# One layer half moved into the attention loop, its experts beside the other half's segment attention

## The chip, the cores and the metric
The kernel runs on the 8 cores of one Trainium2 chip; each core computes one 256-token share of one of two sequences and repeats what its share needs of the sequence, with no traffic between cores. The metric is the device time of the slowest core in microseconds (us), the median of several runs. The engines are TensorE (PE: matmuls and transposes; PEld: its weight loads), VectorE (DVE), ScalarE (ACT), GpSimd (POOL) and SyncE (SP, which issues DMAs). Matmuls write PSUM, eight banks of 128 x 512 fp32.

## The reference, cut to what matters
```python
# x: (2, 1024, 128); layer 0, attention: 16 heads of 8, 4 key/value heads, ALiBi bias
attn = softmax(q @ k.T * scale + slopes * rel);  x = (attn @ v) @ Wo
# layer 0, "fft" block: a linear map of the channels (one 128x128 matrix) + bias
y = real(ifft(fft(x) @ w)) + bias
# layer 1, attention in segments of 128 queries, every second key of the segment
qkv = x @ W_qkv;  out = softmax(qs @ ks[::2].T * scale) @ vs[::2];  x = out @ W_out
# layer 1, experts: a router gives each token weights w over 16 experts
q, k, v = sum_e w[:, e] * (x @ proj[e]);  o = softmax(q @ k.T / sqrt(128)) @ v
out = sum_e w[:, e] * (o @ o_proj[e])
```
Residuals and normalisations stand between these blocks. The first attention (1024 x 1024 scores for 16 heads), is by far the largest part.

## The kernel before, in words
Every core works on 8 tiles of 128 tokens, split into two halves of 4 tiles (f or a = 0 and 1, "even" and "odd"). Each engine has a program of its own, written out in order; semaphores tie them together. The order of a queue is therefore the order of the code.

**First attention.** A loop over n = 0..127 takes one unit a turn: 16 jobs (first the 8 head pairs of half 0, n < 64, then those of half 1) of 8 key blocks each. On PE a turn is: two score products `scores(n, 0)` and `scores(n, 1)` (rows 0 to 63 and rows 64 to 127 of the array, 512 columns each); the two products of `maxima(n + 12)`, also one in each row half, which run 12 units ahead and whose row maxima DVE takes; and `outputs0(n - 2)`, eight short products with 32 columns of weights each. ACT takes the exponential of the two scores. Score banks are three (0 to 2), the output bank is 3, the maxima use 4 to 7. From n = 116 on there are no maxima left. There, in banks 4 to 7, half 0 goes through the first steps of what follows (`heads_T`, `att_T`, `project_T0`, `u_products`).

**Layer tail.** For each half: transpose the heads, normalise (DVE `heads0`), transpose back, project, add (`z_sum`), the linear map (`u_products`), squares (ACT), the root (POOL `norm1`), `v_sums`, `v_stats`, the root (POOL `norm2`), `norm2` on DVE, transpose (`x2_T`), q, k and v products of layer 1, and the split of q and k into three bf16 parts (`split_first`, `split_rest`).

**Replication.** The parts are copied by DMA, row by row, into `q_rep` and `k_rep` (12 copies of q and k parts a half, issued by SP and four of them by POOL).

**Segment attention.** For s = 0..3 (two a half): `seg_max` (PE, then DVE), `seg_rows`, `load_mrow` (DMA), `seg_scores` (PE, then ACT), `seg_out`; then for a half `heads1`, `att1_T`, `project1`, `stats3`, `norm3`, `x3_T`, `routing` (PE), and the router on DVE, some 25 tiny instructions from `route_length` to `route_weights`.

**Experts.** For p = 0..3 (pairs of tiles; p = 0 and 1 hold half 0's tiles), e = 0..15, u = 0, 1: `product` is three matmuls of 384 columns (p = 0) or 256 columns (p > 0), into one bank; ACT or DVE scales the bank by the router's weight and adds it up, POOL adds up ACT's share (`SIDES`). Six banks go round before. Then comes the small last attention and the output experts.

The turn of the loop, and the wait of a product, as they stand in the kernel before (L759 to L766, L1009 to L1018):
```python
for n in range(-AHEAD, NU + 2):
    if 0 <= n < NU:
        scores(n, 0)
        scores(n, 1)
    if 2 - AHEAD <= n < NU - AHEAD:
        maxima(n + AHEAD)
    if n >= 2:
        outputs0(n - 2)
...
if q < 0:
    pe.wait_ge(seg_s_free, NS * QUAD)
elif last == 0:
    pe.wait_ge(y_first, 2 * q + u + 1)
```

## Time and profile before
| | us |
|---|---|
| median of 3 runs | 355.96 (354.78 to 356.29) |
| profiled execution, its own time | 354.51 |
| span of its slowest core in the profile | 352.6 |
| PE busy | 323.1 (92%) |
| DVE, ACT, POOL busy | 265.7, 215.6, 106.9 |

The spans of the eight cores lie between 350.0 and 352.6 us. Busy times of engines overlap; an engine that is not waited for costs nothing. Start times below are us from the start of the span of core 0.

### The profile page before, as it was taken

The page shows a single profiled execution, that of the slowest core. Times are in us where ns is not written, and L with a number is a line of the kernel's source. Part 1 is how long each engine was busy: PE and PEld are TensorE (multiplying, and loading weights), DVE is VectorE, ACT ScalarE, POOL GpSimd, SP SyncE. Part 2 cuts the span into 40 slices and gives each one's busy share as a digit, 9 for nine tenths or more (in the row PEclk, how much of TensorE's full clock was granted, in tenths as well). Part 3 has the DMA queues.
Part 4 walks back from the last instruction along what each step waited for, and adds up shares of the span by engine and source line. Part 5 has one row for each costly group of instructions (what it writes and reads, how often), then busy time and mean ns, then how long its engine had stood idle before and what let it go on. Part 6 is the DMA issues. An engine that isn't in the chain of part 4 may idle for free.

```text
span 352.6 us, 7339 instructions; the slowest of 8 cores (350.0 to 352.6 us)
## 1 busy us (share of the span) xinstructions
PE 323.1 (92%) x2850; PEld 194.6 (55%) x2850; DVE 265.7 (75%) x445; ACT 215.6 (61%) x454; POOL 106.9 (30%) x162
## 2 busy tenths in 40 slices
PE   8888899999999999999999998799779999999691
PEld 5365333333333333333334456587559998999480
DVE  0782999999999999999995026668538879777765
ACT  2465788888888888888887832213432634544321
POOL 1705004443334440000000015420021397776003
PEclk9898999999999999999999999899999999999998
DMA  6492000000000000000000060582000000000000
GB/s 168 116 298 112 1 4 1 3 4 2 2 3 3 1 3 3 1 3 1 3 3 3 1 121 1 133 176 56 6 2 2 1 2 0 3 2 2 0 0 15
DMA packets 7864, 11.08 MB, mean 31 GB/s; under 512 B 1555, under 2 KB 6675, under 8 KB 7318
## 3 DMA queue, kind: packets, MB, share of 16 engines
q1 hardware_dynamic: 7296, 9.20, 10.5%
q0 software_dynamic: 384, 1.05, 1.2%
q8 instruction: 22, 0.36, 0.4%
q10 hardware_dynamic: 150, 0.36, 0.4%
q14 instruction: 12, 0.10, 0.1%
HBM read 7.14 MB, written 0.13 MB: 21 GB/s over the span
## 4 chain that ended last, share of the span: by engine, by line
PE 75%; DVE 11%; ACT 4%; DMA 3%; issue 3%; POOL 2%; SPq 1%; POOLq 0%; DVEq 0%
PE ps_lo L669 21%; PE ps_lo L657 17%; PE ps_hi L635 8%; PE ps_hi L968 3%; PE ps_hi L970 3%; PE ps_hi L969 3%; DMA w<-w_in 2%; PE ps_lo L968 1%; PE ps_lo L969 1%; PE ps_lo L970 1%; PE ps_lo L883 1%; DVE tok L1556 1%; SPq L382 1%; DMA k_rep<-qk_p 1%; PE ps_hi L1048 1%
## 5 line engine op out<-in xcount | busy, mean ns | idle before, releaser
L1320 DVE TENSOR_REDUCE mx<-ps_hi 128x2 f32<-128x1024 f32 x128 | 154.8, 1224 | 17.4 <-PE ps_hi L635 15.7
L1158 ACT ACTIVATE probs<-ps_lo 128x512 f32<-128x512 f32 x256 | 138.5, 598 | 24.8 <-PE ps_lo L657 18.6
L669 PE MATMUL ps_lo<-probs,v_all 128*32 128x256 f32 x1024 | 81.6, 390 | 1.8
L657 PE MATMUL ps_lo<-q,k 64*128 64x512 f32 x256 | 67.1, 495 | 1.4 <-ACT q L1097 1.0
L657 PEld LDWEIGHTS ps_lo<-q,k 64*128 64x128 f32 x256 | 26.0, 183 | 52.7 <-ACT probs L1158 40.4
L635 PE MATMUL ps_hi<-k,q 64*128 64x512 f32 x256 | 53.2, 407 | 0.2 <-DVE mx L1320 0.2
L669 PEld LDWEIGHTS ps_lo<-probs,v_all 128*32 128x32 f32 x1024 | 20.7, 107 | 47.4 <-ACT probs L1158 44.6
L458 POOL TENSOR_SCALAR mx_parts<-mx_whole 128x8 fp32r<-128x8 f32 x16 | 3.7, 234 | 116.7 <-issue 59.5
L528 POOL TENSOR_TENSOR tok_side<-tok_side,y_scaled 128x256 f32<-128x256 f32 (+1 forms) x36 | 28.4, 815 | 8.5 <-ACT y_scaled L1249 8.5
L1556 DVE SCALAR_TENSOR_TENSOR tok<-ps_hi,w_rt,tok 128x256 f32<-128x256 f32 (+1 forms) x52 | 23.9, 509 | 7.0 <-PE ps_hi L970 6.4
L635 PEld LDWEIGHTS ps_hi<-k,q 64*128 64x128 f32 x256 | 25.1, 189 | 4.0 <-ACT q L1097 1.6
L968 PE MATMUL ps_hi<-w_hi,op_hi 128*128 128x256 f32 (+1 forms) x84 | 25.5, 304 | 0.7 <-DVE tok L1556 0.6
L969 PE MATMUL ps_hi<-w_lo,op_hi 128*128 128x256 f32 (+1 forms) x84 | 24.7, 294 | 0.0
L970 PE MATMUL ps_hi<-w_hi,op_lo 128*128 128x256 f32 (+1 forms) x84 | 24.6, 293 | 0.0
L449 POOL TENSOR_TENSOR w_lo<-w_raw,w_hi 128x512 fp32r<-128x512 f32 x16 | 20.5, 1283 | 1.3
L736 PE MATMUL ps_lo<-ones 128*128 128x128 f32 x100 | 17.0, 314 | 1.0 <-POOL half L411 1.0
L968 PEld LDWEIGHTS ps_hi<-w_hi,op_hi 128*128 128x128 f32 x84 | 15.8, 188 | 1.6 <-DVE tok L1556 1.4
L1211 ACT ACTIVATE probs<-ps_lo 128x512 f32<-128x512 f32 x11 | 6.6, 598 | 16.0 <-PE ps_lo L867 16.0
L969 PEld LDWEIGHTS ps_hi<-w_lo,op_hi 128*128 128x128 f32 x84 | 15.8, 188 | 0.0
L970 PEld LDWEIGHTS ps_hi<-w_hi,op_lo 128*128 128x128 f32 x84 | 15.8, 188 | 0.0
L1249 ACT ACTIVATE y_scaled<-ps_hi,w_rt 128x256 f32<-128x256 f32 (+1 forms) x22 | 10.1, 506 | 8.6 <-PE ps_hi L970 8.6
L736 PEld LDWEIGHTS ps_lo<-ones 128*128 128x128 f32 x100 | 14.3, 217 | 1.1 <-POOL half L411 1.0
(306 smaller groups left out, 472.6 us busy)
## 6 DMA issues: line engine op xcount, KB each, us to landing
w_raw<-w_exp SPq DMA_DIRECT2D x4, 1024.0 KB, 11.5
q_rep<-qk_p SPq DMA_DIRECT2D x12, 128.0 KB, 3.8
k_rep<-qk_p POOLq DMA_DIRECT2D x8, 128.0 KB, 3.6
x0T<-x_t SPq DMA_DIRECT2D x2, 256.0 KB, 4.4
q<-mrow SPq DMA_DIRECT2D x32, 4.0 KB
q_rep<-seg_rows SPq DMA_DIRECT2D x2, 256.0 KB, 4.4
k_rep<-seg_rows SPq DMA_DIRECT2D x2, 256.0 KB, 4.9
k_rep<-qk_p SPq DMA_DIRECT2D x4, 128.0 KB, 3.8
```

What stands on the lines that cost most here:

```text
L449: pool.tensor_tensor(w_lo[:, at], w_raw[:, at], w_hi[:, at].bitcast(F32), ALU.subtract).then_inc(w_lo_set, 1)
L528: pool.tensor_tensor(side, side, y_scaled[:, k, u, 0:width], ALU.add).then_inc(y_side_sum, 1)
L635: mm = pe.matmul(max0_banks(m)[:, s * QN:(s + 1) * QN], q0[rows, q_at:q_at + P], k0[rows, k_at:k_at + QN], start=True, stop=True, tile_pos ...
L657: pe.matmul(score0_bank(n, s), k0[rows, k_at:k_at + P], q0[rows, q_at:q_at + QN], start=True, stop=True, tile_position=(s * BAND, 0)).then ...
L669: mm = pe.matmul(o_bank()[32 * r:32 * r + 32, 0:OW], v_all[:, at:at + 32], probs[:, n % P_RING, r * OW:(r + 1) * OW], start=(kb == 0), sto ...
L736: pe.matmul(dst[:, 0:P], ones[:], ones[:], start=True, stop=True)
L968: pe.matmul(dst, hi, w_hi[:, at:at + n], start=True, stop=False)
L969: pe.matmul(dst, hi, w_lo[:, at:at + n], start=False, stop=False)
L970: return pe.matmul(dst, lo, w_hi[:, at:at + n], start=False, stop=True)
L1158: act.activation(probs[:, n % P_RING, a * QN:(a + 1) * QN], score0_bank(n, a), ACT.Exp).then_inc(s0_free, 1)
L1320: dve.reduce_max(mx0[:, j % 2, c, :, i], max0_banks(m).rearrange("p (h n) -> p h n", h=2), AX_X).then_inc(max0_done, 1)
L1556: dve.scalar_tensor_tensor(out=tok[:, t, 0:width], in0=y_bank(p, e, u)[:, 0:width], scalar=w_rt[:, t, e:e + 1], in1=tok[:, t, 0:width], op ...
```

## The change
Half 0 goes through its whole layer tail, its replication and its `seg_max` inside the loop: the steps stand at given turns n (from 66 to 124) of the loop. For that, banks are dealt out anew. In turns 64 to 115 the scores have two banks (0 and 1) and bank 2 serves the tail of half 0, so the order of a turn is now `scores(n, 0)`, `maxima`, `scores(n, 1)`, `outputs0`; from 116 on the scores have four banks (0, 1, 4, 5). After the loop, half 0's `seg_scores` are interleaved with half 1's layer tail. Each half has four banks in the segment attention, so that half 0's experts (p = 0 and 1, banks 4 to 7) run between the steps of half 1's segment attention, which stand at given products i = 2..62. The ring of `probs` falls from 6 to 5. Buffers are laid out so that both halves' data can live together; `value_blocks` (memsets on POOL) is done for half 0 ahead of the loop.

```diff
-P_RING = 6
...
+P_RING = 5
...
+HALF_UNITS = NU // 2
+LONE = NU - AHEAD
...
-SIDES = ((2, 4, 6, 8, 10, 12), (2, 4, 6, 8, 10, 12), (2, 4, 7, 10, 12), (2, 4, 7, 10, 12))
+SIDES = ((2, 4, 7, 10, 12), (2, 4, 6, 8, 10, 12), (2, 4, 7, 10, 12), (2, 4, 7, 10, 12))
...
-Y_BANKS = (2, 3, 6, 7, 4, 5)
+Y_FIRST, Y_REST = (4, 5, 6, 7), (4, 5, 6, 7, 2, 3)
+Y_SPLIT = 2 * E * NQ
+SCORES_AT = (17, 18, 20, 21, 23, 24, 26, 27)
...
-            return bank((2 * n + s) % 3)
+            if n < HALF_UNITS:
+                return bank((2 * n + s) % 3)
+            return bank((2 * n + s) % 2) if n < LONE else bank((0, 1, 4, 5)[(2 * n + s) % 4])
+
+        def half_bank(f, n):
+
+            return bank(4 - 4 * f + n)
...
+                if j == 9:
+                    sp.wait_ge(s0_ps, NU)
+                    load_rows1(0)
+                elif j == 13:
+                    load_part(0, 0)
+                elif j == 14:
+                    load_part(0, 1)
+                    load_part(0, 2)
+            load_mrow(0)
+            load_mrow(1)
+            sp.wait_ge(ot0_ps, 6)
+            load_rows1(1)
+            for part in range(PARTS):
+                load_part(1, part)
+            load_mrow(2)
+            load_mrow(3)
...
+            value_blocks(0)
             for j in range(JOBS):
...
+                if j == 10:
+                    pool.tensor_scalar(w1[:, 0:D], w1[:, 0:D], scale, None, ALU.mult).then_inc(w1_scaled, 1)
+                elif j == 11:
+                    norm1(0, 0, 2, 1)
+                elif j == 12:
+                    norm1(0, 2, 2, 2)
+                    norm2(0)
+                    rows_normalised()
+                elif j == 14:
+                    copies_out(0, 3)
+                    split_rest()
+                    copies_out(0, 1)
+
+            value_blocks(1)
...
+                k = 2 * n + s
+                if n < HALF_UNITS:
+                    if k >= 3:
+                        pe.wait_ge(s0_free, k - 2)
+                elif n < LONE:
+                    pe.wait_ge(s0_free, k - 1)
+                elif k < 2 * LONE + 4:
+                    pe.wait_ge(s0_free, 2 * LONE - 1 + s)
+                    pe.wait_ge(max0_done, NU)
+                else:
+                    pe.wait_ge(s0_free, k - 3)
...
             for n in range(-AHEAD, NU + 2):
+                by_turns = HALF_UNITS <= n < LONE
                 if 0 <= n < NU:
                     scores(n, 0)
+                    if not by_turns:
+                        scores(n, 1)
+                if 2 - AHEAD <= n < LONE:
+                    maxima(n + AHEAD)
+                if by_turns:
                     scores(n, 1)
-                if 2 - AHEAD <= n < NU - AHEAD:
-                    maxima(n + AHEAD)
                 if n >= 2:
                     outputs0(n - 2)
...
-                if k in (1, 3):
-                    heads_T(k // 2, 0)
-                elif k == 5:
+
+                if n in (66, 69, 72, 75):
+                    piece = (n - 66) // 3
+                    heads_T(piece // 2, 0, piece % 2 * QUAD, QUAD)
+                elif n == 78:
                     att_T(0)
-                elif k == 9:
+                elif n == 81:
                     project_T0(0)
-                elif k == 11:
-                    u_products(0)
+                elif n == 84:
+                    u_products(0, 0)
+                elif n == 89:
+                    u_products(0, 1)
+                elif n == 99:
+                    x2_T(0)
+                elif n == 102:
+                    q1_product(0)
+                elif n == 105:
+                    k1_product(0)
+                elif n == 108:
+                    v1_product(0)
+                elif n == 117:
+                    seg_max(0)
+                    seg_max(1)
+                elif n in (118, 119):
+                    seg_max(n - 116)
+                elif n == 120:
+                    seg_rows(0)
+                    seg_max(4)
+                elif n in (121, 122, 123):
+                    seg_max(n - 116)
+                elif n == 124:
+                    seg_rows(1)
+
             for f in range(NQ):
                 heads_T(f, 1)
-
-
-            keep_warm(res_bank(0), 3)
+            seg_scores(0)
+            seg_scores(1)
             att_T(1)
-            keep_warm(res_bank(0), 2)
+            seg_scores(2)
+            seg_scores(3)
             project_T0(1)
-            keep_warm(res_bank(0), 4)
-            u_products(1)
-            x2_T(0)
-            keep_warm(res_bank(0), 4)
-            qkv_products(0)
-            pe.wait_ge(v_set, NQ)
-            keep_warm(bank(3), 4)
+            seg_scores(4)
+            seg_scores(5)
+            u_products(1, 0)
+            u_products(1, 1)
+            seg_scores(6)
+            seg_scores(7)
+            seg_out(0)
+            seg_out(1)
+            heads1_T(0)
+            residual(0)
+            att1_T(0)
             x2_T(1)
+            project1(0)
+            q1_product(1)
+            k1_product(1)
+            v1_product(1)
             keep_warm(bank(3), 3)
-            qkv_products(1)
-            keep_warm(bank(3), 14)
...
+            def second_half(i):
+
+                if i in (2, 4, 6, 8):
+                    seg_max(2 * HG + (i - 2) // 2)
+                elif i == 9:
+                    seg_rows(2)
+                elif i in (10, 12, 14, 16):
+                    seg_max(3 * HG + (i - 10) // 2)
+                elif i == 17:
+                    seg_rows(3)
+                elif i == 25:
+                    seg_out(2)
+                elif i == 29:
+                    seg_out(3)
+                elif i == 32:
+                    heads1_T(1)
+                    residual(1)
+                elif i == 36:
+                    att1_T(1)
+                elif i == 39:
+                    project1(1)
+                elif i == 47:
+                    x3_T(1)
+                elif i == 51:
+                    routing(1)
+                if i in SCORES_AT:
+                    seg_scores(2 * QUAD + SCORES_AT.index(i))
...
+                        k = 2 * (E * p + e) + u
+                        last = y_last_in(k)
+                        if last is None:
+                            if k == 3:
+                                pe.wait_ge(ex_in, 1)
+                            elif k >= Y_SPLIT:
+                                pe.wait_ge(w_set, NQ)
+                        elif last[1] == 0:
+                            pe.wait_ge(y_first, 2 * last[0] + last[2] + 1)
+                        elif last[1] in SIDES[last[0]]:
+                            pe.wait_ge(y_side, sides_until(*last))
...
+            seg_exp(0)
+            seg_exp(1)
+            att_copy(1)
+            for n in range(2, 6):
+                seg_exp(n)
+            squares(1, 0)
+            squares(1, 1)
+            seg_exp(6)
+            seg_exp(7)
+            attended(0)
+            tokens_T(1)
+            tokens_kept(1)
+            q1_copy(1)
+            k1_copy(1)
+            v1_copies(1)
...
+            for s in range(2):
+                for k in range(HG):
+                    seg_max(s * HG + k)
+                seg_rows(s)
+            heads0(4)
+            heads0(5)
             z_sum(1)
-            norm2(0)
-            v_sums(1)
+            seg_o(0)
+            v_sums(1, 0)
+            v_sums(1, 1)
+            seg_o(1)
             v_stats(1)
...
+            norm2(1)
             stats3(0)
-            seg_o(3)
+            split_first(1, 0)
             norm3(0)
-            heads1(2)
-            heads1(3)
+            split_first(1, 1)
+            split_rest(1)
```

What this does to the order of the queues is shown at three places. First PE in the loop, turns 64 and later (L657 and L745 are the scores, L635 and L714 the maxima, L669 and L757 the outputs, L774 a piece of `heads_T`). Before, the same turns:
```order
L657 MATMUL ps_lo<-q,k 128x512 x2
L635 MATMUL ps_hi<-k,q 128x512 x2
L669 MATMUL ps_lo<-probs,v_all 32x256 x4
L657 MATMUL ps_lo<-q,k 128x512 x2
L635 MATMUL ps_hi<-k,q 128x512 x2
```
And after:
```order
L745 MATMUL ps_lo<-q_1,k 128x512
L714 MATMUL ps_hi<-k,q_1 128x512 x2
L745 MATMUL ps_lo<-q_1,k 128x512
L757 MATMUL ps_lo<-probs,v_all 32x256 x4
L774 MATMUL ps_lo<-ident_sb,heads 128x128 x4
L745 MATMUL ps_lo<-q_1,k 128x512
L714 MATMUL ps_hi<-k,q_1 128x512 x2
L745 MATMUL ps_lo<-q_1,k 128x512
```
The two scores of a unit no longer stand next to each other, and pieces of the tail stand between turns.

Second, PE right behind the loop. Before (L736 are filler products, L845 is `seg_max`):
```order
L683 MATMUL ps_lo<-ident_sb,heads 128x128 x16
L736 MATMUL ps_hi<-ones 128x128 x3
L688 MATMUL ps_lo<-ident_sb,att 128x128 x4
L736 MATMUL ps_hi<-ones 128x128 x2
L702 MATMUL ps_lo<-attT,wo_sb 128x512
L736 MATMUL ps_hi<-ones 128x128 x4
L707 MATMUL ps_lo<-cm,zT 128x256 x4
L688 MATMUL ps_hi<-ident_sb,xa 128x128 x4
L736 MATMUL ps_hi<-ones 128x128 x4
L723 MATMUL ps_hi<-xs,wk 128x256 x2
```
After (L911 are half 0's `seg_scores`, L926 its `seg_out`, L937 `heads1_T`, L942 `residual`):
```order
L774 MATMUL ps_lo<-ident_sb,heads 128x128 x16
L911 MATMUL ps_hi<-q_rep_even,k_rep_even 64x128 x16
L779 MATMUL ps_lo<-ident_sb,att 128x128 x4
L911 MATMUL ps_hi<-q_rep_even,k_rep_even 64x128 x16
L793 MATMUL ps_lo<-attT,wo_sb 128x512
L911 MATMUL ps_hi<-q_rep_even,k_rep_even 64x128 x16
L803 MATMUL ps_lo<-cm,zT 128x256 x4
L911 MATMUL ps_hi<-q_rep_even,k_rep_even 64x128 x16
L926 MATMUL ps_hi<-probs,v_blk_even 32x128 x32
L937 MATMUL ps_hi<-ident_sb,probs 128x128 x8
L942 MATMUL ps_hi<-xa,ident_sb 128x512
```
Half 1's tail is what it was; half 0's segment attention has taken the place of the filler.

Third, POOL ahead of the loop, in the changed kernel (in the kernel before, `mx_parts`, L458 there, follows the copies at once):
```order
L480 MEMSET wk 128x256
L484 COPY wk<-w 128x64 x2
L498 MEMSET v_blk_even 128x1024
L499 MEMSET v_blk_even 64x32
L500 MEMSET v_blk_even 64x32
L549 TENSOR_SCALAR mx_parts<-mx_whole 128x8
L551 TENSOR_TENSOR mx_parts<-mx_whole,mx_parts 128x8
```
Three memsets now stand between the copies and the first job's `mx_parts`.

## Rows read from the trace of the kernel before
**Rows 1.** Busy times by stretch: us, then busy us (count) an engine
```profile
120.00:187.60 67.60, 66.61 (x640) 25.38 (x636) 63.81 (x59) 58.31 (x118) 6.69 (x17) 1.00 0.01 2
187.60:208.70 21.10, 20.55 (x173) 9.70 (x169) 3.68 (x10) 14.41 (x31) 0.43 (x2) 1.00 0.14 31
208.70:303.50 94.80, 84.67 (x868) 72.95 (x869) 67.14 (x189) 34.69 (x82) 38.69 (x50) 0.98 0.19 40
```
**Rows 2.** Timeline of PE in one turn of the loop: start, us, instruction
```profile
121.27 0.50 PE L657 MATMUL ps_lo<-q,k 64*128 64x512 f32 x2
121.60 0.40 PE L635 MATMUL ps_hi<-k,q 64*128 64x512 f32 x2
121.94 0.64 PE L669 MATMUL ps_lo<-probs,v_all 128*32 128x256 f32 x8
122.51 0.50 PE L657 MATMUL ps_lo<-q,k 64*128 64x512 f32 x2
```
**Rows 3.** Timeline of DVE and of ACT where each ran without waiting
```profile
17.76 4.63 DVE L1320 TENSOR_REDUCE mx<-ps_hi 128x2 f32<-128x1024 f32 x4 [0.80 <-PE ps_hi L635]
...
191.67 2.08 ACT L1158 ACTIVATE probs<-ps_lo 128x512 f32<-128x512 f32 x4 [1.23 <-PE ps_lo L657]
```
**Rows 4.** Timeline of PE, turns without maxima, scores together and apart
```profile
191.07 0.50 PE L657 MATMUL ps_lo<-q,k 64*128 64x512 f32 x2
191.50 0.64 PE L669 MATMUL ps_lo<-probs,v_all 128*32 128x256 f32 x8
192.07 0.74 PE L657 MATMUL ps_lo<-q,k 64*128 64x512 f32 x2
192.75 0.64 PE L669 MATMUL ps_lo<-probs,v_all 128*32 128x256 f32 x8
```
**Rows 5.** Timeline of PE, steps of half 0's tail between turns
```profile
196.57 0.66 PE L688 MATMUL ps_hi<-ident_sb,att 128*128 128x128 f32 x4
...
201.87 1.13 PE L702 MATMUL ps_hi<-attT,wo_sb 128*128 128x512 f32 x2
...
205.16 1.99 PE L707 MATMUL ps_hi<-cm,zT 128*128 128x256 f32 x8
```
**Rows 6.** Busy times of a stretch of DVE's tail work
```profile
209.70:215.00 5.30, 4.67 (x33) 3.67 (x31) 4.63 (x17) 0.60 (x1) 1.84 (x4) 1.00 0.30 50
```
**Rows 7.** Timeline ahead of the loop, and of POOL's memset
```profile
32.58 0.25 POOL L458 TENSOR_SCALAR mx_parts<-mx_whole 128x8 fp32r<-128x8 f32 x1
...
33.26 0.27 PE L643 MATMUL ps_lo<-ident_sb,mx_parts 128*16 128x128 f32 x1 [1.04 <-POOL mx_parts L460]
...
215.63 1.80 POOL L471 MEMSET v_blk<- 128x2048 f32 x1
```
**Rows 8.** Timeline of PE behind the loop, waypoints
```profile
208.66 1.97 PE L683 MATMUL ps_lo<-ident_sb,heads 128*128 128x128 f32 x16 [0.51 <-ACT heads L1075]
...
215.06 1.99 PE L707 MATMUL ps_lo<-cm,zT 128*128 128x256 f32 x8
...
241.48 0.41 PE L845 MATMUL ps_hi<-k_rep,q_rep 128*128 128x64 bf16 x8 [0.55 <-DMA k_rep<-qk_p]
...
250.88 1.08 PE L883 MATMUL ps_lo<-probs,v_blk 128*32 128x128 f32 x32 [0.25 <-ACT probs L1211]
...
266.65 1.06 PE L929 MATMUL ps_hi<-sim_n,x0T 128*128 128x16 f32 x8
```
**Rows 9.** Timeline of DVE: segment maximum, router's first and last, scaling
```profile
248.81 0.69 DVE L1410 TENSOR_REDUCE mx<-ps_hi 128x8 f32<-128x512 f32 x1 [1.10 <-PE ps_hi L845]
...
267.83 0.22 DVE L1482 TENSOR_TENSOR rt<-ps_hi,r 128x64 f32<-128x64 f32 x1 [0.66 <-PE ps_hi L929]
...
273.30 0.22 DVE L1514 TENSOR_TENSOR w_rt<-rt,r 128x64 f32<-128x64 f32 x1
...
275.09 1.14 DVE L1556 SCALAR_TENSOR_TENSOR tok<-ps_hi,w_rt,tok 128x384 f32<-128x384 f32 x2 [0.23 <-PE ps_lo L970]
```
**Rows 10.** Timeline of SP: the last replication DMA of half 1
```profile
237.56 0.55 SPq L386 DMA_DIRECT2D k_rep<-qk_p  x1
```
**Rows 11.** Busy times of a stretch at a lower granted clock (PEclk third from last)
```profile
227.00:230.00 3.00, 2.84 (x6) 1.85 (x6) 0.37 (x1) 0.02 (x1) 0.00 (x0) 0.50 1.04 224
```

890 lines of the change are left out of this document (470 added, 420 removed).

## The prediction
> **What bounds the kernel now.** I read the span by stretches first, then the timelines inside each. The loop's second half (turns 64 to 115) lasts 67.6 us and PE is busy for 66.6 of it, DVE for 63.8, ACT for 58.3 [rows 1]. The reader is to see that PE sets this pace and that DVE is close behind. One turn on PE is the scores at 121.27, the maxima 0.33 later, the outputs 0.34 later, and the next turn's scores 0.57 later: 1.24 us [rows 2]. DVE's reduction of a unit's maxima takes (4.63 - 1.23)/3 = 1.13 us when it waits for nothing, and an exponential (2.08 - 0.60)/3 = 0.49, so 0.99 for ACT's two [rows 3]. 52 turns by 1.24 are 64.5 us; the other 3.1 are short waits at the jobs' starts. The last 12 turns have no maxima, and with the steps of half 0's tail between them take 21.1 us [rows 1].
>
> Behind the loop, from 208.7 to the first product of p = 2 at 303.5, 94.8 us pass [rows 1]. There no engine is the bound: a chain is. Half 1's tail runs from 208.66 until its copies have landed at 241.48, then the segment attention until the router at 266.65 [rows 8], then the router until its weights at 273.3 [rows 9], and only then do the products of p = 0 and 1 run freely. This is the part where the change can save time.
>
> **1. Ahead of the loop: +1.5 us.** PE waits 1.04 us for POOL's first `mx_parts`, which POOL starts at 32.58 as soon as it is free [rows 7]. The three memsets of `value_blocks(0)` now stand ahead of it on POOL. The large one is 128 x 1024, half of the one that takes 1.80 us [rows 7]: 0.9, and with two small ones and their waits 1.5. PE's next placements stand behind this transpose in its queue, and the loop behind them. Nothing hides it; the bounds are 0.9 and 2.3.
>
> **2. The turn in the new order: +12.5 us.** Today the two scores run side by side in the two row halves of the array, and so do the two maxima. In the new order score 0 (upper rows) stands ahead of maxima 0 (upper rows too), then maxima 1, then score 1 (both lower rows). The maxima can still pair, but each score is alone: three slots where there are two. Two scores together are followed by the outputs after 0.43 us; where the second had to start later, after 0.68 [rows 4]. That is 0.25 for a slot, and the spacing of the turn's blocks (0.33) bounds it above. I take 0.24: 52 x 0.24 = 12.5 us. The lower bound is nothing, if the row halves really ran independently of the order (a rival below). PE is busy 98.5% here, so nothing hides it [rows 1].
>
> The Trainium skill, "TensorEngine Tiling (Array Packing)", Key Properties, says that tiles operate independently and that different ones can run their loads and matmuls in parallel; by that alone the slot could be free. Its page "TensorE: Matmul & The Clock Gate", in Step-by-step, says that matmuls stay in program order and only weight loads are pulled ahead; by that maxima 0 holds up what stands behind it, and the slot is paid.
>
> **3. Half 0's tail in the turns before 116: +9.2 us of PE.** Four transposes in a row cost 0.66 less the overlap, 0.59; a 512-column fp32 product 1.05; four products of 256 columns 1.92, and half as much for k [rows 5]. There are four quarters of `heads_T`, one `att_T`, one `x2_T` (6 x 0.59 = 3.5), the projection and the q product (2.1), the map in two pieces (2.0), k (1.0), and v, eight small products counted as four transposes (0.6). The sum is 9.2. DVE gets `heads0`, `z_sum`, `v_sums` and `v_stats` of one half, which are its 4.63 us in [rows 6], and two splits of 0.6, with waits some 7 in all. DVE needs 52 x 1.13 + 7 = 66 us and PE now takes about 90, so this is hidden, as are ACT's 4 us more (52 x 0.99 + 4 + job steps = 59). With two score banks a copy of 0.5 to 1 us on ACT still delays a score, and `v_stats` after `v_sums` delays a maximum: I take 2.5 us of stalls, and 1.7 less of the old waits at jobs' starts, which slower turns absorb. Bounds 0 and 6. The turns 64 to 115 then take 67.6 + 12.5 + 9.2 + 0.8 = 90.1 us, **+22.5**.
>
> **4. The last 12 turns: -3.5 us.** Half 0's steps (5.8 us by the same prices) leave, eight `seg_max` of 0.3 and two small transposes enter (3.0), and four score banks remove some 0.7 of waiting. 21.1 becomes 17.6. The copies' landing is close: if `q_rep` is late for the first `seg_max` at turn 117, this gain is gone.
>
> **5. Behind the loop: -16.1 us.** Half 1's tail is the same chain to the end of the map, 217.05 - 208.66 = 8.4 us [rows 8], as its steps still wait for each other and half 0's scores fill the gaps. `seg_out` twice (1.08 each [rows 8]) waits for the last exponentials: heads at 12.6, `att1_T` at 15.5, `project1` until 18.3. Then comes DVE's queue: `stats3`, the root on POOL (1.4), `norm3`, `split_first`, `split_rest`, until 25.1. The router's chain from 267.83 to 273.5 takes 5.7 [rows 9] and begins with a piece of 0.5 ahead of it: weights at 31.3, where they are at 64.8 today (273.5 - 208.7). Half 1's copies are issued until 27.1, and land 3.9 later, as from 237.56 to 241.48 [rows 8, 10]: at 31. Both arrive together, and p = 0 runs from 32.0.
>
> p = 0: 28 products at 0.52 (14.6), seven `seg_max`, two row transposes, eight `seg_scores`, two `seg_out` (7.4) and 2 us in which DVE is behind, since in the first 16 products it does ten scalings of 0.53 beside eight maxima of 0.6 and the rows (1.14/2 and 0.69 less overlap [rows 9]): until 56. p = 1 is bound by DVE: 18 scalings at 0.40, `heads1`, `stats3`, `norm3` and a router of 5.7 in pieces are 18.5, and PE waits for `norm3` and again for the weights before bank 2 may be used. I reckon 22.7: p = 2 starts, in effect, at 78.7. 94.8 becomes 78.7.
>
> **6. The clock: +1.6 us.** After a wait of PE of 1.9 us the granted clock was 0.50 from 227 to 230 [rows 11], and the products in it took about twice their time, some 1.6 us lost. In 5, PE waits 3.4 us for the copies (27.5 to 31), so p = 0 will start at 1.2 GHz. Bounds 0 and 4.
>
> **Sum.** 1.5 + 22.5 - 3.5 - 16.1 + 1.6 = +6.0. Against the profiled execution's 354.5 that is 360.5; the median of the runs is 1.4 above that execution, so 355.96 + 6.0 = **361.9**, and I say 361.5. The chain behind the loop gets shorter by hiding under other work, but the work it hides under is the loop, and PE has no room there.
>
> **The rivals.**
> (a) *The row halves run independently*, and score 0 with maxima 0 goes beside maxima 1 with score 1. Then term 2 is nothing: 361.9 - 12.5 = 349.4, faster. For it: pairs start within 0.01 us of each other today. Against it: maxima 1 stands behind maxima 0 in the same queue. It decides if a slot costs under 0.12 us. Chance 0.14. A mechanism that the tiling page of the Trainium skill would allow, as said in 2.
> (b) *More is saved behind the loop.* Without DVE's lag and PE's waits, p = 0 and 1 would take PE's own work: 32.0 + 22 + 16.3 = 70.3, so -24.5 and not -16.1, and without the clock's term 355.96 - 4.0 = 352. With half of that it is 356. For it: DVE is busy only 67.1 of 94.8 us there today [rows 1]. Against: it gets all of half 1's segment work between scalings, with four banks of slack instead of six. Chance 0.16 (0.10 faster, 0.06 the same).
> (c) *Two score banks bind.* A bank's cycle is score to exponential 0.60 (191.07 to 191.67 [rows 3, 4]), the exponential 0.60 and a hand-over, 1.25 in all, below the new turn of 1.48. It decides where ACT has over 0.2 us of other work in a turn, which is in some 20 turns; at 0.4 each, and with the row maxima's DMA delayed by the replication's traffic, +8: 370, slower. Chance 0.12.
> (d) *Gains and losses cancel* by errors of the sum, within 0.5%: chance 0.06.
>
> **How the numbers follow.** The forecast (358 to 367) has 0.52. Adding the cases: slower 0.64 (forecast and c), the same 0.12 (b, d), faster 0.24 (a, b). About 0.5% (1.8 us) is what a measurement of this kernel can tell from no change. The range goes from (a), 349, to just under (c), 369.
>
> **What the profile would show.** Right in 2: in turns 64 to 115 scores start singly, and a turn without extras lasts 1.47 us; wrong if it lasts 1.24. Right in 3: the stretch of these turns is 88 to 93 us, PE over 97% busy, DVE under 80%. Right in 1: the first `mx_parts` at about 34 and PE's wait ahead of it 2.5 us. Right in 5: router weights of half 0 some 31 us behind the first `heads_T` after the loop, and p = 2 starting 76 to 82 us behind it. Right in 6: a granted clock of 0.5 around the start of p = 0. The prediction fails if turns keep their 1.24 us, or if p = 1 runs at PE's pace.

## The result and the profile after

The changed kernel takes **363.50 us** (median of 4 runs, 362.37 to 364.12) where the kernel before, run beside it, took 355.79. The ratio is 1.0218, with a 95% interval of 1.0187 to 1.025: slower by 7.7 us. The forecast was 361.5 us and slower. The profiled execution took 363.67 us, its slowest core's span is 361.9. One of the eight executions of the last kernel below (a_best) ran in a slower state of the chip; it is in its median and not in its ratio.

The page of the changed kernel, slowest core (core 6): busy time by engine, then PE and its granted clock in 40 slices of 9 us, then the chain that ended last.

```profile
PE 323.6 (89%) x2728; PEld 190.5 (53%) x2728; DVE 264.7 (73%) x446; ACT 215.4 (60%) x454; POOL 112.1 (31%) x172
...
PE   8986889999999999999999999877789877999691
...
PEclk9699899999999999999999999998799999699988
...
PE 65%; DVE 17%; ACT 5%; issue 4%; POOL 4%; DMA 3%; SPq 0%; POOLq 0%; DVEq 0%; ACTq 0%
```

The three stretches that answer to [rows 1], on core 6 (us, then busy us and count of PE, PEld, DVE, ACT, POOL, then the granted clock). They are turns 64 to 115, the last 12 turns, and from behind the loop to the first product of p = 2.

```profile
123.70:207.00 83.30, 81.61 (x693) 37.01 (x693) 70.01 (x84) 62.64 (x133) 18.71 (x34) 1.00 0.09 27
207.00:224.30 17.30, 16.30 (x205) 7.20 (x205) 6.75 (x14) 13.47 (x27) 0.78 (x3) 1.00 0.02 5
224.30:306.40 82.10, 67.84 (x651) 54.42 (x651) 54.62 (x154) 29.73 (x65) 29.91 (x39) 0.96 0.10 27
```

67.6 became 83.3 (forecast 90.1), 21.1 became 17.3 (forecast 17.6), and 94.8 became 82.1. The last one flatters the change: p = 2 starts, but its first products still wait for DVE. Taken to the start of p = 3, less the 11.5 us that a p = 2 without waits takes, the part behind the loop went, in the median of the cores, from 94.8 to 85.2 us (forecast 78.7). Another 3.2 us are lost ahead of turn 64.

**The turn of the loop.** PE on core 6, two turns (start, us, instruction). L745 is a score, L714 the maxima, L757 the outputs.

```profile
128.22 0.50 PE L745 MATMUL ps_lo<-q,k 64*128 64x512 f32 x1
128.23 0.72 PE L714 MATMUL ps_hi<-k,q 64*128 64x512 f32 x2
128.56 0.39 PE L745 MATMUL ps_lo<-q,k 64*128 64x512 f32 x1
128.88 0.64 PE L757 MATMUL ps_lo<-probs,v_all 128*32 128x256 f32 x8
129.46 0.50 PE L745 MATMUL ps_lo<-q,k 64*128 64x512 f32 x1
129.47 0.72 PE L714 MATMUL ps_hi<-k,q 64*128 64x512 f32 x2
129.95 0.49 PE L745 MATMUL ps_lo<-q,k 64*128 64x512 f32 x1
130.37 0.64 PE L757 MATMUL ps_lo<-probs,v_all 128*32 128x256 f32 x8
130.94 0.50 PE L745 MATMUL ps_lo<-q,k 64*128 64x512 f32 x1
```

The first turn has the new order and lasts 1.24 us, exactly as [rows 2]. Score 0 and one product of the maxima start 0.01 us apart, score 1 and the other 0.33 later: two slots, not three. The second turn lasts 1.48, because its score 1 starts 0.49 behind score 0. ACT shows why, in the same stretch:

```profile
128.81 1.09 ACT L1313 ACTIVATE probs<-ps_lo 128x512 f32<-128x512 f32 x2 [0.91 <-PE ps_lo L745]
130.05 1.08 ACT L1313 ACTIVATE probs<-ps_lo 128x512 f32<-128x512 f32 x2 [0.16 <-PE ps_lo L745]
```

The two exponentials of the turn at 128.22 end at 128.81 + 1.09 = 129.90, and score 1 of the next turn, which needs the bank of the second, starts at 129.95. A score 1 that is late puts off its own outputs and the next score 0, the turn is 1.48, and the following score 1 is then in time again. So turns alternate. This is a wait for a bank, and the forecast had put the same 0.24 us down to the order.

**Ahead of the loop.** On POOL the three memsets stand where they were expected, and PE waits for what is behind them (POOL, then PE, then the windows of core 6, columns as above):

```profile
32.26 0.94 POOL L498 MEMSET v_blk_even<- 128x1024 f32 x1
...
33.70 0.24 POOL L549 TENSOR_SCALAR mx_parts<-mx_whole 128x8 fp32r<-128x8 f32 x1
```
```profile
34.38 0.38 PE L722 MATMUL ps_lo<-ident_sb,mx_parts 128*16 128x128 f32 x2 [2.91 <-POOL mx_parts L551]
```
```profile
34.00:36.00 2.00, 1.62 (x6) 0.95 (x6) 0.00 (x0) 0.70 (x2) 0.20 (x1) 0.79 0.00 0
36.00:38.00 2.00, 2.00 (x6) 1.00 (x6) 0.85 (x1) 0.94 (x2) 0.00 (x0) 0.50 0.01 4
```

The transpose came 1.1 us later than in [rows 7], where it had waited 1.04. But core 0 of [rows 7] came late to this place, as its granted clock was down to 0.50 from 26 to 28 us. Cores of the kernel before that come there at a clock of 1.00 wait 1.6 us, as core 1:

```profile
30.11 0.38 PE L643 MATMUL ps_lo<-ident_sb,mx_parts 128*16 128x128 f32 x2 [1.63 <-POOL mx_parts L460]
```

So the memsets add 1.3 us to this wait. On core 6 the granted clock then fell to 0.50 (1.2 GHz) for the placements that follow, and the first score came at 40.13 instead of 37.55. This repeats: the changed kernel and the three below that keep its memsets ahead of the loop (a_pair, a_s1last, a_warm) have 32 cores together. On the 20 of them that wait 2.25 us or more here, the first score comes 5.5 to 5.8 us behind the transpose; on the other 12, which wait less as their clock had been down before, 4.3 us. Where the memsets are not ahead of the loop (before, b_order, b_two, b_both, b_y4, a_vb, a_vw, a_side and a_dve), it is 4.3 on 63 of 72 cores.

**Behind the loop.** PE on core 6, the waypoints that answer to [rows 8]. H0, the first transposes of heads, is at 224.30.

```profile
224.30 1.97 PE L774 MATMUL ps_lo<-ident_sb,heads 128*128 128x128 f32 x16 [0.50 <-ACT heads L1203]
...
250.13 0.60 PE L1101 MATMUL ps_hi<-w_hi,op_hi 128*128 128x384 f32 x1 [1.39 <-POOL op_lo L581]
...
256.60 0.44 PE L1101 MATMUL ps_hi<-w_hi,op_hi 128*128 128x384 f32 x1 [2.25 <-ACT tok L1382]
```

The first product starts at H0 + 25.8, the first that needs the router's weights (product 4) at H0 + 32.3; the forecast had the weights at 31.3 and p = 0 running from 32.0. Up to here term 5 holds. What follows is longer than forecast. The windows around the start of p = 0 and, later, in p = 2:

```profile
250.00:253.00 3.00, 2.87 (x9) 2.68 (x9) 2.59 (x14) 0.26 (x1) 0.00 (x0) 0.53 0.74 160
253.00:256.00 3.00, 1.35 (x12) 0.94 (x11) 2.55 (x13) 0.03 (x1) 0.00 (x0) 0.90 0.00 0
256.00:259.00 3.00, 2.40 (x15) 2.08 (x16) 2.31 (x4) 1.60 (x3) 0.00 (x0) 0.67 0.00 0
259.00:262.00 3.00, 3.00 (x27) 2.53 (x26) 1.78 (x5) 0.84 (x2) 0.00 (x0) 0.76 0.00 0
```
```profile
300.00:310.00 10.00, 7.46 (x51) 6.51 (x51) 8.76 (x33) 2.66 (x7) 5.11 (x7) 0.91 0.00 1
310.00:320.00 10.00, 10.00 (x68) 10.00 (x67) 5.19 (x12) 4.29 (x12) 3.80 (x7) 0.75 0.01 3
```

In p = 1 DVE is busy for 8.76 of 10 us and PE for 7.46; after it the clock falls once more, in p = 2, where PE alone sets the pace. Which cores this hits differs: p = 2 took 16.6 us on core 6 and 14.0 on core 4, whose whole span was 354.5.

### The profile page after: what moved, and what is told of

It reads as the page before. It is cut to its first block, busy times and chain, and to the rows that moved or that the text cites. A ratio compares the mean times of both kernels' runs of the same rounds, so it can differ in the third digit from the quotient of the medians.

```text
span 361.9 us, 7121 instructions; the slowest of 8 cores (354.5 to 361.9 us)
## 1 busy us (share of the span) xinstructions
PE 323.6 (89%) x2728; PEld 190.5 (53%) x2728; DVE 264.7 (73%) x446; ACT 215.4 (60%) x454; POOL 112.1 (31%) x172
## 4 chain that ended last, share of the span: by engine, by line
PE 65%; DVE 17%; ACT 5%; issue 4%; POOL 4%; DMA 3%; SPq 0%; POOLq 0%; DVEq 0%; ACTq 0%
PE ps_lo L757 17%; PE ps_lo L745 15%; PE ps_hi L714 7%; PE ps_hi L1101 3%; DVE mx L1661 3%; ACT probs L1313 3%; PE ps_hi L1103 2%; PE ps_hi L1102 2%; DVE tok L1758 2%; DMA w<-w_in 2%; PE ps_lo L774 1%; PE ps_hi L1176 1%; PE ps_lo L803 1%; PE ps_lo L648 1%; DMA q<-mrow 1%
## 5 line engine op out<-in xcount | busy, mean ns | idle before, releaser
L1313 ACT ACTIVATE probs<-ps_lo 128x512 f32<-128x512 f32 x244 | 132.5, 597 | 34.6 <-PE ps_lo L745 31.0
L745 PE MATMUL ps_lo<-q,k 64*128 64x512 f32 x244 | 80.4, 484 | 3.3 <-ACT q L1225 1.0
L757 PE MATMUL ps_lo<-probs,v_all 128*32 128x256 f32 x1024 | 81.6, 391 | 1.3 <-ACT heads L1203 0.3
L714 PE MATMUL ps_hi<-k,q 64*128 64x512 f32 x256 | 69.7, 431 | 0.8 <-DVE mx L1661 0.8
L745 PEld LDWEIGHTS ps_lo<-q,k 64*128 64x128 f32 x244 | 32.0, 183 | 53.5 <-ACT probs L1313 39.9
L1758 DVE SCALAR_TENSOR_TENSOR tok<-ps_hi,w_rt,tok 128x256 f32<-128x256 f32 (+1 forms) x66 | 32.4, 518 | 19.2 <-PE ps_hi L1103 18.1
L1101 PE MATMUL ps_hi<-w_hi,op_hi 128*128 128x256 f32 (+1 forms) x108 | 37.7, 349 | 7.3 <-DVE tok L1758 3.7
L757 PEld LDWEIGHTS ps_lo<-probs,v_all 128*32 128x32 f32 x1024 | 20.5, 107 | 42.3 <-ACT probs L1313 26.0
L1103 PE MATMUL ps_hi<-w_hi,op_lo 128*128 128x256 f32 (+1 forms) x108 | 34.0, 315 | 0.0
L1102 PE MATMUL ps_hi<-w_lo,op_hi 128*128 128x256 f32 (+1 forms) x108 | 33.8, 313 | 0.0
L714 PEld LDWEIGHTS ps_hi<-k,q 64*128 64x128 f32 x256 | 29.9, 190 | 5.3 <-issue 2.3
L1102 PEld LDWEIGHTS ps_hi<-w_lo,op_hi 128*128 128x128 f32 x108 | 21.9, 203 | 0.2 <-issue 0.2
L491 POOL TENSOR_TENSOR w_lo<-w_raw,w_hi 128x512 fp32r<-128x512 f32 x16 | 20.5, 1280 | 1.3
L1225 ACT ACTIVATE q<-ps_lo,w 128x512 fp32r<-128x512 f32 x16 | 10.8, 688 | 7.7 <-PE ps_lo L649 7.5
L1382 ACT ACTIVATE tok<-ps_hi,w_rt 128x256 f32<-128x256 f32 (+1 forms) x8 | 3.7, 498 | 17.3 <-DVE w_rt L1655 9.6
L489 POOL CAST w_hi<-w_raw 128x512 fp32r<-128x512 f32 x16 | 9.8, 610 | 0.5
```

Source lines behind the costliest of these rows:

```text
L491: pool.tensor_tensor(w_lo[:, at], w_raw[:, at], w_hi[:, at].bitcast(F32), ALU.subtract).then_inc(w_lo_set, 1)
L714: mm = pe.matmul(max0_banks(m)[:, s * QN:(s + 1) * QN], q0[a][rows, q_at:q_at + P], k0[rows, k_at:k_at + QN], start=True, stop=True, tile_ ...
L745: pe.matmul(score0_bank(n, s), k0[rows, k_at:k_at + P], q0[a][rows, q_at:q_at + QN], start=True, stop=True, tile_position=(s * BAND, 0)).t ...
L757: mm = pe.matmul(o_bank()[32 * r:32 * r + 32, 0:OW], v_all[:, at:at + 32], probs[:, n % P_RING, r * OW:(r + 1) * OW], start=(kb == 0), sto ...
L1101: pe.matmul(dst, hi, w_hi[:, at:at + n], start=True, stop=False)
L1102: pe.matmul(dst, hi, w_lo[:, at:at + n], start=False, stop=False)
```

## The experiments

"Stretch" is the time from the outputs of turn 64 to those of turn 116, in the median of the cores. They lie within 0.6 us of each other, in a_s1last within 1.4.

| kernel | us, median | ratio to before (95%) | stretch |
|---|---|---|---|
| before | 355.4 to 356.3 | 1 | 67.4 |
| changed | 363.50 | 1.0218 (1.0187 to 1.025) | 83.1 |
| b_order: before, new order | 356.26 | 1.0007 (0.9983 to 1.0031) | 67.3 |
| b_two: before, two banks | 365.49 | 1.0275 (1.0251 to 1.0298) | 77.5 |
| b_both: before, both | 360.80 | 1.0140 (1.0121 to 1.016) | 71.7 |
| a_pair: changed, old order | 368.34 | 1.0355 (1.0325 to 1.0384) | 87.5 |
| a_s1last: changed, score 1 last | 374.00 | 1.0515 (1.0471 to 1.0558) | 95.0 |
| a_vb: changed, memsets later | 360.17 | 1.0123 (1.0086 to 1.016) | 83.1 |
| a_warm: changed, six fillers | 360.46 | 1.0136 (1.0093 to 1.0178) | 83.1 |
| b_y4: before, four banks in p < 2 | 357.49 | 1.0048 (1.0024 to 1.0072) | 67.4 |
| a_vw: a_vb and a_warm | 358.35 | 1.0063 (1.0042 to 1.0084) | 83.1 |
| a_side: a_vw, six side experts | 357.86 | 1.0058 (1.0031 to 1.0085) | 82.8 |
| a_dve: a_vw, half scalings in p = 1 | 355.69 | 0.9978 (0.9958 to 0.9999) | 83.1 |
| a_best: a_side, more fillers | 357.44 | 1.0056 (1.0037 to 1.0075) | 83.1 |

### The order of the turn and the number of banks

**b_order**, in the kernel before:

```
+                by_turns = NU // 2 <= n < NU - AHEAD
                 if 0 <= n < NU:
                     scores(n, 0)
-                    scores(n, 1)
+                    if not by_turns:
+                        scores(n, 1)
                 if 2 - AHEAD <= n < NU - AHEAD:
                     maxima(n + AHEAD)
+                if by_turns:
+                    scores(n, 1)
```

> The kernel before with one change: in turns 64 to 115 the second score stands behind the turn's maxima (score 0, maxima, score 1), with the three score banks of before. Theory SLOT (term 2 of the prediction): the row halves keep the program's order, each score is alone in its slot, 52 turns by 0.24 us = +12.5, so some 368 us, and the stretch of turns 64 to 115 lasts 80 us instead of 67.5. Theory BANK: a score and a maxima product in different row halves pass each other freely, the order costs nothing (within 1 us of before), and what the changed kernel loses in these turns beyond the moved work is a wait for the second of only two score banks.

**b_two** (n is the turn, s the score; later turns go round three banks again):

```
         def score0_bank(n, s):
+            if NU // 2 <= n < NU - AHEAD:
+                return bank((2 * n + s) % 2)
...
+                if NU // 2 <= n < NU - AHEAD:
+                    pe.wait_ge(s0_free, 2 * n + s - 1)
```

> The kernel before with one change: in turns 64 to 115 the scores use two banks instead of three, both scores stay at the turn's head. Theory SLOT: a bank's cycle (0.60 to the exponential, 0.60 for it, 0.05) is 1.25 us, the length of a turn, so little is lost: 0 to 3 us. Theory BANK: score 1 is read by the second exponential, which ends 0.60 + 0.50 + 0.60 = 1.70 us after the pair started, and everything behind it on PE waits with it; the turn goes to between 1.5 and 1.75, so +13 to +25 us for 52 turns.

**b_both** is the two edits together.

> The kernel before with both: two score banks and the order score 0, maxima, score 1 in turns 64 to 115; no tail of half 0 in them. Theory SLOT: +12.5 from the order, nothing or little from the banks: 366 to 371 us, turns of 1.48. Theory BANK: turns alternate between 1.24 and 1.48 as score 1 finds its bank free or not, 52 by 0.12 = +6 us: 362, and less than with the old order and two banks.

**a_pair** is the changed kernel with `scores(n, 0)` and `scores(n, 1)` at the turn's head again.

> The changed kernel with one part undone: both scores stand at the head of turns 64 to 115 again, ahead of the maxima, still with two score banks and with half 0's tail in these turns. Theory SLOT: the slot is given back, 12.5 us less than the changed kernel, 351 us. Theory BANK: the pair waits for both banks, and this order is slower than the changed kernel's, by 5 to 15 us: 369 to 378.

The four decide between the theories. The order alone costs nothing that can be measured: 356.26 us beside 356.02, and the stretch is 67.3. PE in b_order, core 1, one turn from its first score to the next turn's:

```profile
130.05 0.49 PE L657 MATMUL ps_lo<-q,k 64*128 64x512 f32 x1
130.06 0.72 PE L635 MATMUL ps_hi<-k,q 64*128 64x512 f32 x2
130.39 0.39 PE L657 MATMUL ps_lo<-q,k 64*128 64x512 f32 x1
130.72 0.64 PE L669 MATMUL ps_lo<-probs,v_all 128*32 128x256 f32 x8
131.28 0.50 PE L657 MATMUL ps_lo<-q,k 64*128 64x512 f32 x1
```

In the program, both products of the maxima stand between the scores, the one of the upper row half first. The one that starts 0.01 us behind score 0 can only be that of the other, lower half, as products of one half stand 0.33 us apart in every row here: it has passed its neighbour. The trace names it, too: in the program only the lower half's product raises the semaphore that DVE waits for, and in the trace each product carries the semaphore that it raises. Of the 391 pairs of maxima that the trace of b_order has in this stretch (eight cores, 122 to 186 us), this product starts first in all; in the kernel before, in none of 391. Only the start is out of order. DVE, which waits for that semaphore, begins here:

```profile
130.82 1.23 DVE L1324 TENSOR_REDUCE mx<-ps_hi 128x2 f32<-128x1024 f32 x1
```

That is 0.27 us behind the end of the lower product (130.55) and 0.05 behind that of the upper one (130.78). The trace has the semaphore raised at 130.80, and in all 391 pairs 0.02 us behind the end of the upper product, the one that was overtaken.

Two banks alone cost 9.5 us (10.1 in the stretch), below the 13 to 25 that theory BANK gave; in the new order 4.8 (4.3 in the stretch), where it gave 6. The second score's bank is free once both exponentials are done. ACT and PE in b_two, core 1:

```profile
130.01 1.09 ACT L1162 ACTIVATE probs<-ps_lo 128x512 f32<-128x512 f32 x2 [0.46 <-PE ps_lo L661]
```
```profile
130.83 0.81 PE L661 MATMUL ps_lo<-q,k 64*128 64x512 f32 x2
131.17 0.71 PE L637 MATMUL ps_hi<-k,q 64*128 64x512 f32 x2
131.81 0.64 PE L673 MATMUL ps_lo<-probs,v_all 128*32 128x256 f32 x8
```

The exponentials end at 131.10; until then the pair that began at 130.83 can't be finished, everything behind it waits, and the turn, up to the next pair at 132.38, lasts 1.55 us. With score 1 a slot later the bank is asked for 0.34 later, and half of the turns lose nothing. In the changed kernel the same: a_pair is 4.8 us slower than it (4.4 in the stretch; theory BANK gave at least 5). So the new order is no cost at all. It is what keeps the lost bank cheap.

**a_s1last** carries this one step further:

```
                 if n >= 2:
                     outputs0(n - 2)
+                if by_turns:
+                    scores(n, 1)
```

> The changed kernel with score 1 moved behind the outputs too, in turns 64 to 115: score 0, maxima, outputs, score 1. The order itself is free (the last runs showed it), so this asks only when score 1 best asks for its bank. Theory EVEN: what is lost is a wait for the bank of score 1, and half a turn later it is always free; the turn falls to 1.25 us, some 4 us less than the changed kernel: 359 to 360. Theory LATE: the second exponential then starts later too, next to the first of the next turn, and the wait moves to score 0; no gain, or up to 5 us more: 363 to 368.

It is 10.5 us slower than the changed kernel. PE on core 7, from one score 1 to the next but one:

```profile
174.12 0.51 PE L745 MATMUL ps_lo<-q,k 64*128 64x512 f32 x2
...
175.36 0.49 PE L745 MATMUL ps_lo<-q,k 64*128 64x512 f32 x1
176.30 0.50 PE L745 MATMUL ps_lo<-q,k 64*128 64x512 f32 x1 [0.45 <-ACT probs L1313]
176.31 0.72 PE L714 MATMUL ps_hi<-k,q 64*128 64x512 f32 x2
```

Score 1 now goes beside the next turn's score 0 (x2 at 174.12). That score 0 is then the second for ACT, its bank comes free late, and the score 0 behind waits for it, as theory LATE had it; the score 1 of 175.36 stands alone meanwhile. In these rows ACT's own work on `xb` (175.14 to 175.64) delays the bank further; ten microseconds on, without it, a score 1 stands alone at 184.97 and the next score 0 starts 0.43 later, at 185.40. The loss is twice what LATE gave.

### Ahead of the loop, and the clock at the start of p = 0

**a_vb**

```
-            value_blocks(0)
             for j in range(JOBS):
...
+                if j == 1:
+                    value_blocks(0)
```

> The changed kernel with half 0's three memsets of the value blocks moved on POOL from ahead of the loop to behind job 1's work. Theory WORK: term 1's sum is all of it, 1.1 us of waiting goes: 362.3. Theory CLOCK: the longer wait of PE (2.91 us instead of 1.04) is also what lets the granted clock fall to 0.50 ahead of the first score; without it the first score starts 2.5 us or more earlier and the whole gain is 2.5 to 3.6 us: 360 to 361.

It gave back 3.3 us, two and a half times the 1.3 that the memsets add to the wait. The memsets are at 43.54 on core 5, hidden. On cores that come to the transpose at a full clock, the wait is that of the kernel before, as on core 7:

```profile
30.84 0.38 PE L723 MATMUL ps_lo<-ident_sb,mx_parts 128*16 128x128 f32 x2 [1.64 <-POOL mx_parts L550]
```

On core 5, where the clock had been down before, the transpose runs at 32.89 without a wait, and the windows from 32 to 38 all have a granted clock of 1.00:

```profile
36.00:38.00 2.00, 1.02 (x6) 0.51 (x5) 1.28 (x3) 1.35 (x3) 0.00 (x0) 1.00 0.00 0
```

In the median of the cores the first score comes at 36.10 instead of 38.56. That median varies by a microsecond between kernels that are the same up to there: over all traces named above it is 36.4 without the memsets and 37.9 with them. Theory CLOCK holds.

**a_warm**

```
+                        if k == 4:
+                            keep_warm(bank(3), 6)
                         if last is None:
```

> The changed kernel with six small products (128x128, into a free bank) in front of the fifth product of p = 0, where PE waits 2.25 us for the first scaling. The kernel before has such a filler at this place, the changed one has not. Theory CLOCK: filling this wait keeps the granted clock up in the next 6 us (0.67 and 0.76 there, some 1.7 us lost): 1 to 2 us less, 362. Rival: the granted clock was at 0.53 already from 250 to 253, the fillers run at that level, take as long as the wait, and nothing is gained: 363 to 364.5.

It measured 3.0 us less than the changed kernel, more than either theory gave. At its place the trace shows 1.4 (products 4 to 33 take 27.9 us instead of 29.3), and 2.0 up to the start of p = 3. The rest is not this edit's: the first score came 1.1 us earlier (37.43), where nothing was changed. In the trace, on core 6 the fillers run at half the clock until 257.40, and from there every product takes its short time, where the changed kernel had 0.67 and 0.76 for six microseconds.

```profile
255.39 2.26 PE L840 MATMUL ps_lo<-ones 128*128 128x128 f32 x12
257.40 0.42 PE L1101 MATMUL ps_hi<-w_hi,op_hi 128*128 128x384 f32 x1
```

**a_vw**, both edits together:

> The changed kernel with both of the edits that made it faster: the memsets of half 0's value blocks behind job 1's work, and the six fillers ahead of the fifth product of p = 0. If the two gains (3.3 and 3.0 us, at two places 200 us apart) are separate: 357.2, slower than before by 0 to 2 us. If part of the second was luck of the clock elsewhere (the trace shows only 1.4 us at its place): 358.5 to 359.

358.35 us: 5.2 us less than the changed kernel, not 6.3. The smaller second gain (1.8 us behind a_vb's) fits the 1.4 to 2.0 of the trace.

### Behind the loop

**b_y4**, in the kernel before:

```
-            return bank(Y_BANKS[(2 * (E * p + e) + u) % len(Y_BANKS)])
+            k = 2 * (E * p + e) + u
+            return bank(Y_BANKS[k % 4] if p < 2 else Y_BANKS[(k - 4 * E) % len(Y_BANKS)])
...
-                        back = len(Y_BANKS) // 2
+                        back = 2 if p < 2 or (p == 2 and e < 2) else len(Y_BANKS) // 2
...
-                            keep_warm(y_bank(0, 2, 0), 6)
+                            keep_warm(bank(Y_BANKS[4]), 6)
```

> The kernel before with one change: the expert products of p = 0 and 1 go round four PSUM banks instead of six (p = 2 and 3 keep six). It asks what four banks cost behind the loop. Theory SLACK: PE runs at most four products ahead of the scalings, and each group of DVE's work between them is now waited for: +2 to +5 us, 358 to 361, all of it between the first product and p = 2. Rival WORK: what makes p = 0 and 1 long in the changed kernel is the segment attention that stands in it and DVE's load, not the banks: within 1 us of before here.

Slower by 1.5 us, between the two. The trace has 1.8 of it behind the loop: the first four products take 5.65 us instead of 4.59, products 4 to 33 take 18.28 instead of 16.96, and the rest of p = 1 loses nothing. Four banks have a price, but in p = 0 alone, and a small one.

**a_side**

```
-SIDES = ((2, 4, 7, 10, 12), (2, 4, 6, 8, 10, 12), ...
+SIDES = ((2, 4, 6, 8, 10, 12), (2, 4, 6, 8, 10, 12), ...
```

> The last kernel with another part of the change undone: in p = 0 the experts 2, 4, 6, 8, 10 and 12 go through ScalarE and GpSimd again (now 2, 4, 7, 10 and 12), which takes two scalings of 384 columns off DVE. Theory DVE: DVE is the bound of p = 0 and 1 behind the loop, so up to 1.2 us less. Theory PE: in p = 0 PE was busy for 27.9 of 29.3 us, so nothing is gained there: within 0.5 us.

0.5 us less than a_vw, with intervals that overlap; the trace shows the same 0.5 at its place (27.4 instead of 27.9). This alone is inconclusive, and at most a small part of the miss.

**a_dve**

```
+                if p == 1:
+                    width //= 2
                 dve.scalar_tensor_tensor(out=tok[:, t, 0:width], ...
```

> The changed kernel with the same two edits, and in p = 1 DVE's scalings take only half of the columns (128 of 256), so half of what these experts add in p = 1 is left out. PE's work stays. Theory DVE (term 5 of the prediction: p = 1 is bound by DVE): some twenty scalings of 0.44 us shorten by 0.1 to 0.15 each, so the time falls by 2 to 3 us against the kernel with the two edits. Theory CHAIN: PE waits in p = 1 for single results (a norm, the router's weights), not for the sum of DVE's work: less than 1 us.

2.7 us less than a_vw. What PE waited for on core 6 in p = 1, first in a_vw, then in a_dve (total us, times, longest):

```profile
PE ps_hi L1102 <- DVE tok L1761: 3.1, 4, 1.2
PE ps_lo L780 <- DVE xb L1534: 1.2, 1, 1.2
```
```profile
PE ps_hi L1102 <- DVE tok L1763: 1.9, 4, 0.7
PE ps_lo L780 <- DVE xb L1534: 1.4, 1, 1.4
```

Only the first kind, waits for scalings, got shorter (3.1 to 1.9). The second, for a norm, stayed, and so did three more for single results in a chain (0.6, 0.5 and 0.3 us in a_vw; 0.5, 0.5 and 0.3 in a_dve). At its place this is 1.2 us (products 33 to 64 take 19.3 instead of 20.5). The rest came where nothing was changed: from the start of p = 3 to the last map's products, a_dve takes 24.3 us in the median of the cores and a_vw 25.4. In a_vw most cores run the last attention at a lower clock, as core 6 here:

```profile
332.00:336.00 4.00, 2.35 (x11) 1.63 (x10) 3.62 (x9) 0.99 (x3) 0.00 (x0) 1.00 0.00 0
336.00:341.00 5.00, 4.99 (x30) 4.70 (x30) 3.10 (x9) 2.40 (x7) 0.00 (x0) 0.66 0.00 0
```

The kernel before takes 24.2 for this part on all cores, though it waits at the same places. On the three cores of a_vw on which p = 2 took 15.5 us instead of 14.0, this part took 24.2 to 24.3: each core pays once, here or there. In a_dve four cores pay 0.9 in p = 2 (14.4 us instead of 13.5) and none pays later. Why before doesn't pay, and a_dve less, is not shown by these runs. So each theory has its half of p = 1: in a_vw PE waits 3.1 us there for scalings, of which the halved width took 1.2, and 2.6 for single results.

**a_best** tried to buy the clock with fillers instead:

```
+            keep_warm(o_bank(), 5)
             pe.wait_ge(lo_set, 1)
             place_rows(0)
...
+                    pe.wait_ge(v0_sb, 1)
+                    keep_warm(o_bank(), 5)
...
                 elif i == 47:
+                    keep_warm(bank(1), 6)
                     x3_T(1)
+                elif i == 50:
+                    keep_warm(bank(1), 6)
+                elif i in (61, 62):
+                    keep_warm(bank(1), 3)
...
+                        elif k in (65, 67):
+                            keep_warm(bank(1), 3)
```

> The kernel of the side experts (both edits, and six side experts in p = 0), with more small fillers where PE waits: five ahead of the first placement (a wait of 0.7 to 1.6 us), five ahead of the first transpose of maxima (up to 1.6), six ahead of the transposes of the second half's rows in p = 1 (1.2), six ahead of the product behind them (1.2), and three at each of four waits of 0.5 to 0.8 around the start of p = 2. Theory CLOCK: the short waits are what lets the granted clock fall some microseconds later; the first score comes 1 to 2 us earlier on the late cores and the half-clock stretch of p = 3 (1.2 us on most cores) is gone: 355 to 356.5, the same as before the change. Rival: the waits are for DVE and not for PE's work, the fillers overrun some of them, and the clock falls anyway: 358 to 359.

The rival was nearer, though the time lies below its range too: 357.44 us, 0.4 less than a_side and within its interval; the ratio to before is unchanged (1.0056 after 1.0058). The first score comes at 36.2 where it came at 36.5, and the part from p = 3 to the last map still takes 25.5 in the median. What the fillers did change is p = 2: it takes 14.0 on all eight cores, where it took 15.5 to 15.8 on three cores of a_side. No version with the whole computation beat the kernel before; the nearest stay 0.6% behind it.

## Why the prediction came out as it did

The sign and the time were right, and not for the reasons given; that they agree is luck. Term 2 put 12.5 us on an order that costs nothing, where a wait for a bank, which rival (c) held, costs 4.3 of the stretch. That is 8 us too much, and the other terms were too small by about 8. In the median of the cores the stages give 3.2 + 15.7 - 3.7 - 9.6 = 5.6 us, the runs 7.7. The runs time the slowest core: behind the start of p = 3 three of the eight cores take 1.2 us more than before, core 6 among them, and core 6 is another 1.9 behind the median by the start of p = 3.

- **Term 1 (+1.5)** had the right wait, nearly its size (1.3 us), and too small a cost. The whole was 3.2 to 3.3 (the first score 2.2 later and the turns up to 64 another 1.0, in the median of the cores; a_vb gave back 3.3, though in its trace turn 64 still comes 0.7 later than before). What it left out is the fall of the granted clock behind the wait: 1.2 to 1.5 us on each core where it came (5.5 to 5.8 instead of 4.3). The range that it gave, up to 2.3, did not hold it.
- **Term 2 (+12.5)** is the step that failed. It said that in the new order each score is alone and a turn has three slots. b_order measured +0.2 us for this order, with an interval of -0.6 to +1.1 us. Rival (a) was right about the mechanism. Its time of 349 did not come, as two score banks cost 4.8 us (b_both), and as terms 1, 3 and 5 were worse than forecast.
- **Rival (c)** named the right resource and mis-sized its cycle. It counted one exponential (0.60 + 0.60 + 0.05 = 1.25 us). ACT serves score 0 first, so for score 1 it is 0.60 + 1.09 + 0.05 less the 0.34 by which it starts later: 1.40 us, above a turn of 1.24. It was also said to matter only in turns with other work on ACT; it bites in every second turn.
- **Term 3 (+9.2, with +0.8 of stalls)** held nearly: the changed stretch less that of b_both is 83.1 - 71.7 = 11.4 us, forecast 10.0. What the other 1.4 are is not shown. The stretch as a whole came out at +15.7 instead of +22.5.
- **Term 4 (-3.5)** was right: -3.7.
- **Term 5 (-16.1) and term 6 (+1.6)**, together -14.5, came to -9.6. The chain up to product 4 was right to 0.3 us. The first product of p = 1 came at H0 + 59.2 (core 6, 283.47) and not 56.0: 1.4 us of it is the clock (a_warm), so term 6 was right in place and near in size (1.6), and four banks are worth about 1.8 (b_y4, measured in the kernel before); a_side's 0.5 for DVE's scalings is seen in the trace alone. p = 1, counted up to where p = 2 effectively starts, took 26.0 us and not 22.7. Term 5 called it bound by DVE's sum; PE waits 3.1 us there for scalings, 1.2 of them for the half of their width that a_dve leaves out, and 2.6 for single results. The sum in the forecast had two such waits, the trace has four (for a norm, the attention's rows twice, and its transposed rows). The rest of p = 1's excess is open.
- Of the signs named ahead, scores that start apart were seen in every turn and a turn of 1.47 us in every second, and the turn of 1.24 that was to refute term 2 in the others. A sign must be one that only one mechanism can give: the bank's wait gives 1.48 too. Two more signs missed: the stretch was 83.1 us with DVE busy for 84% (88 to 93, under 80%), and p = 2 started in effect at 85.2 (76 to 82).
- The sentence "PE is busy 98.5% here, so nothing hides it" leaned on a number that can't carry it. In b_two, where PE demonstrably waits for banks, its busy time in the stretch is 100%:

```profile
120.37:197.86 77.49, 77.49 (x636) 30.89 (x635) 64.17 (x58) 59.99 (x117) 6.31 (x16) 1.00 0.01 2
```

On the pages of the Trainium skill that were weighed: the rule in "TensorEngine Tiling (Array Packing)", Key Properties, that tiles work independently, is what the turns show (1.24 us in b_order). The rule in "TensorE: Matmul & The Clock Gate", Step-by-step, that matmuls stay in program order, does not hold for their starts across the two row halves here: by it, at the forecast's 0.24 us a slot, b_order would be 12.5 us slower, and it is 0.2 (interval -0.6 to +1.1).

## What to carry to other kernels

Before taking a PSUM bank away, work out the cycle of each bank from the trace: from the product that fills it to the end of the last read ahead of it on the reading engine, also of the reads that serve other banks first. If a bank is scarce, issue the product that needs it as late in the turn as its partner in the other row half allows, and no later. And price a new wait of PE by what runs at the lower granted clock behind it as well: here 1.3 us more of waiting cost 3.3 in the runs.
